# Tile transitions of a linear-attention layer with a low-rank FFN: other places and another order for the side work between U1 and V2

## What was changed

Where side work of the tile transition is stored and when it is done.

The next tile's x r gets eight places (HF; the eighth lies in the first place of `mc`), so that GpSimd makes seven of them ahead of the norm's sums and the eighth after `d` block 30; ScalarE and VectorE split all eight in one run. In the V1/U2 groups the weight parts are made a unit earlier in the stream. VectorE applies the first norm to one feature group in each of the eight V1/U2 groups. Key units 11 to 15 go round four PSUM banks. Two one-column activations (`warm`) come ahead of the Ln and the Gelu. The last tile keeps its old places of weight parts within the V1/U2 groups.

```diff
+HF = (4, 5, 7, 8, 9, 10, 11, 12)
+def qk_bank(t, i):
+    return (3, 2, 1, 0, 3)[i - EARLY - 8] if t > 0 and i >= EARLY + 8 else 2 + i % 2
...
+        at("t12", 512, F32, R2 + 32768)
...
             def h_scale(t, k0, k1):
-                rbuf, hf, ring = (3, 0, 2) if t == 0 else (6, 8, 4)
+                rbuf = 3 if t == 0 else 6
...
-                    if kc >= ring:
-                        gp.wait_ge(*on("h_c", t, kc - ring))
-                    gp.tensor_tensor(tmp(hf + kc % ring), xa(t, kc), tmp(rbuf), ALU.mult).then_inc(*up("hf", t, kc))
+                    if t == 0 and kc >= 2:
+                        gp.wait_ge(*on("h_c", t, kc - 2))
+                    gp.tensor_tensor(tmp(kc % 2 if t == 0 else HF[kc]), xa(t, kc), tmp(rbuf), ALU.mult).then_inc(*up("hf", t, kc))
...
                 if t + 1 < NT:
-                    h_scale(t + 1, 0, 4)
-                sums((1, t), t)
-                if t + 1 < NT:
-                    h_scale(t + 1, 4, KC)
+                    h_scale(t + 1, 0, KC - 1)
+                    sums((1, t), t, 1, KC - 1)
+                    gp.wait_ge(*on("used", POS[t, "d", 30]))
+                    h_scale(t + 1, KC - 1, KC)
+                    sums((1, t), t, KC - 1, KC)
+                else:
+                    sums((1, t), t)
...
             def qk_unit(t, i):
-                bank = 2 + i % 2
+                bank = qk_bank(t, i)
...  VectorE, last MLP blocks and U1
-                        ahead(n + LEADD - 1)
+                        ahead(n + LEADD - (oc < KC - 1))
...
                 if t + 1 < NT:
-                    for kc in range(4):
+                    for kc in range(KC):
                         h_part(t + 1, kc)
+                ln_var((1, t))
                 ahead(POS[t, "u1", 1] + LEADD)
-                ln_var((1, t))
-                if t + 1 < NT:
-                    for kc in range(4, KC):
-                        h_part(t + 1, kc)
                 ln_mr((1, t))
...
-                ahead(POS[t, "v1", 0] + 1)
+                ahead(POS[t, "v1", 0] + (2 if t + 1 < NT else 1))
...  VectorE, V1/U2 groups
                     if oc % 4 == 0:
-                        ahead(POS[t, "u2", g])
-                    if oc % 4 == 2:
-                        ahead(POS[t, "u2", g] + 1)
-                    kc = oc // 2
-                    if oc < 16 and oc % 2 == 0:
-                        if kc == 0:
+                        if g == 0:
                             v.wait_ge(*on("ln_sum", (1, t), KC - 1))
                             v.wait_ge(*on("z_c", t, KC - 1))
-                        v.tensor_tensor(xa(t, kc), xa(t, kc), tmp(4), ALU.mult).then_inc(*up("z_r", t, kc))
-                    elif oc < 16:
-                        v.wait_ge(*on("z_r", t, kc))
-                        v.tensor_tensor(xa(t, kc), xa(t, kc), tmp(5), ALU.subtract).then_inc(*up("z_ln", t, kc))
-                    if t + 1 < NT and oc % 4 == 3:
-                        ahead(POS[t, "u2", g] + 2)
-                        if g < 7 and (EARLY + g) % 2 == 1:
-                            qk_ev(t + 1, EARLY + g)
-                if t + 1 == NT:
-                    ahead(NBLK)
+                        v.tensor_tensor(xa(t, g), xa(t, g), tmp(4), ALU.mult).then_inc(*up("z_r", t, g))
+                    if oc % 4 == 2:
+                        v.wait_ge(*on("z_r", t, g))
+                        v.tensor_tensor(xa(t, g), xa(t, g), tmp(5), ALU.subtract).then_inc(*up("z_ln", t, g))
+                    if t + 1 < NT:
+                        if oc % 4 == 1:
+                            ahead(POS[t, "u2", g] + 2)
+                        if oc % 4 == 3:
+                            ahead(POS[t, "u2", g] + 4)
+                            if g < 7 and (EARLY + g) % 2 == 1:
+                                qk_ev(t + 1, EARLY + g)
+                    else:
+                        if oc % 4 == 0:
+                            ahead(POS[t, "u2", g])
+                        if oc % 4 == 2:
+                            ahead(POS[t, "u2", g] + 1)
...  VectorE, V2
-                    if oc in (2, 6):
-                        ahead(POS[t, "v2", oc // 4] + LEADD)
+                    if oc in (1, 3, 5):
+                        ahead(POS[t, "v2", 0] + 3 + oc // 2)
...  ScalarE
+            def warm(function):
+                s.activation(sb["lr"][:, 0:1], eps, function)
...
             def ln_mean(key):
                 s.wait_ge(*on("ln_mm", key, 0))
+                if key[0] == 1 and key[1] + 1 < NT:
+                    s.wait_ge(*on("h_c", key[1] + 1, 2))
...
+                            if oc == 0:
+                                warm(AF.Ln)
...
                 if t + 1 < NT:
-                    for kc in range(4):
+                    for kc in range(KC):
                         h_part(t + 1, kc)
-                ahead(POS[t, "u1", 1] + LEAD)
+                ahead(POS[t, "u1", 1] + LEAD - 1)
                 ln_mean((1, t))
-                if t + 1 < NT:
-                    for kc in range(4, KC):
-                        h_part(t + 1, kc)
                 ln_rsqrt((1, t))
...
+                warm(AF.Gelu_apprx_tanh)
+                ahead(POS[t, "v1", 0] + (2 if t + 1 < NT else 1))
                 if t + 1 < NT:
                     qk_ev(t + 1, 2)
-                ahead(POS[t, "v1", 0] + 1)
                 for oc in range(IC):
                     g = oc // 4
-                    if oc % 4 == 0:
-                        ahead(POS[t, "u2", g])
-                    if oc % 4 == 2:
-                        ahead(POS[t, "u2", g] + 1)
+                    if t + 1 < NT:
+                        if oc % 4 == 2:
+                            ahead(POS[t, "u2", g] + 2)
+                    else:
+                        if oc % 4 == 0:
+                            ahead(POS[t, "u2", g])
+                        if oc % 4 == 2:
+                            ahead(POS[t, "u2", g] + 1)
...
                     if t + 1 < NT and oc % 4 == 3:
-                        ahead(POS[t, "u2", g] + 2)
+                        ahead(POS[t, "u2", g] + 4)
...
                 if t + 1 < NT:
+                    ahead(POS[t, "v2", 0] + 3)
                     qk_ev(t + 1, EARLY + 7)
                 for oc in range(KC):
-                    if oc in (2, 6):
-                        ahead(POS[t, "v2", oc // 4] + LEAD)
+                    if oc in (1, 2, 4, 5):
+                        ahead(POS[t, "v2", 0] + (0, 4, 5, 0, 6, 7)[oc])
```

More of the change, by code:

```diff
@@ L263, in pool_program, with sums @@
         def pool_program(gp):
-            def sums(key, t):
-                for kc in range(1, KC):
+            def sums(key, t, k0=1, k1=KC):
+                for kc in range(k0, k1):
                     gp.wait_ge(*on("ln_sq", key, kc))
@@ L704, in h_part @@
                 v.wait_ge(*on("h_a", t, kc))
-                v.scalar_tensor_tensor(part("nc", kc), tmp(kc % 2 if t == 0 else 8 + kc % 4), sb["g1x"][:, kc:kc + 1], part("na", kc).bitcast(F32),
+                v.scalar_tensor_tensor(part("nc", kc), tmp(kc % 2 if t == 0 else HF[kc]), sb["g1x"][:, kc:kc + 1], part("na", kc).bitcast(F32),
                                        ALU.mult, ALU.subtract).then_inc(*up("h_c", t, kc))
@@ L718, in qk_ev @@
                 v.wait_ge(*on("used", POS[(t,) + QK[i]]))
-                v.tensor_copy(part(QK[i][0], i % 8), ps[2 + i % 2][:, :]).then_inc(*up("qk_dve", t, i))
+                v.tensor_copy(part(QK[i][0], i % 8), ps[qk_bank(t, i)][:, :]).then_inc(*up("qk_dve", t, i))
             v.wait_ge(*on("iota", 1))
@@ L1000, in h_part @@
                     s.wait_ge(*on("used", POS[t - 1, "d", 31]))
-                split(part("na", kc), tmp(kc % 2 if t == 0 else 8 + kc % 4), ("h_a", t, kc), sb["g1a"][:, kc:kc + 1])
+                split(part("na", kc), tmp(kc % 2 if t == 0 else HF[kc]), ("h_a", t, kc), sb["g1a"][:, kc:kc + 1])
             def ln_squares(key, t, kc):
@@ L1018, in qk_ev @@
                 s.wait_ge(*on("used", POS[(t,) + QK[i]]))
-                s.activation(part(QK[i][0], i % 8), ps[2 + i % 2][:, :], AF.Copy).then_inc(*up("qk_act", t, i))
+                s.activation(part(QK[i][0], i % 8), ps[qk_bank(t, i)][:, :], AF.Copy).then_inc(*up("qk_act", t, i))
             s.wait_ge(*on("consts"))
@@ L1124, in act_program @@
                         n = POS[t, "d", half * 16 + oc * 2 + 1]
-                        ahead(n + LEAD - 1)
+                        ahead(n + LEAD - (oc < KC - 1))
                         if half == 1:
+                            if oc == 0:
+                                warm(AF.Ln)
                             s.wait_ge(*on("z", t, 1, oc))
```

## The computation

```python
# B, T, D = 2, 8192, 1024; 8 heads of 128; INTER 4096; RANK 256; float32
def attn(x):                                        # linear attention + gated MLP
    h = rmsnorm(x, attn_norm_w)
    q, k, v = h @ Wq, h @ Wk, h @ Wv
    o = rmsnorm(causal_linear_attention(q, k, v), out_norm_w)   # chunks of 128, running state S
    x = x + o @ Wo
    h = rmsnorm(x, mlp_norm_w)
    return x + (silu(h @ Wgate) * (h @ Wup)) @ Wdown
def ffn(x):                                         # low rank
    P = x @ U1                                      # 1024 -> 256
    H = gelu(P @ V1 + b1)                           # 256 -> 4096
    return (H @ U2) @ V2 + b2                       # 4096 -> 256 -> 1024
x = layernorm(x + attn(x))
x = layernorm(x + ffn(x))
```

## Where the time went without the edit

| what | value |
|---|---|
| time, median of 3 runs | 2890.61 us (2873.71 to 3123.38) |
| the profiled execution's own time | 2879.39 us |
| its span on the slowest core | 2877.9 us (cores: 2862.9 to 2877.9) |
| TensorE matmul busy | 2701.5 us, 94% |
| VectorE busy | 1754.6 us, 61% |
| ScalarE busy | 1309.0 us, 45% |
| GpSimd busy | 693.0 us, 24% |
| granted TensorE clock, mean of the cores | 0.959 to 0.975 |
| chain that ended last | TensorE 84%, VectorE 6%, issue 4%, ScalarE 3%, GpSimd 1% |

### Its profile

The page is one execution under the profiler, slowest core; times in us unless marked ns, Lnnn a source line. Parts: engine busy times, 40 slices in busy tenths (PEclk is TensorE's granted clock), DMA queues, the critical chain, the costliest instruction groups (busy, mean ns, idle before and its releaser), DMA issues.

```text
span 2877.9 us, 37819 instructions; the slowest of 8 cores (2862.9 to 2877.9 us)
## 1 busy us (share of the span) xinstructions
PE 2701.5 (94%) x12316; PEld 2228.0 (77%) x12316; DVE 1754.6 (61%) x2001; ACT 1309.0 (45%) x1785; POOL 693.0 (24%) x484
## 2 busy tenths in 40 slices
PE   7898999999998999999998899999989899999974
PEld 6787878888886778888886787888867788888863
DVE  6675355664667666555567666655576656545676
ACT  6453144543445545434444535434455545434453
POOL 0000300322132062341150152231240333101313
PEclk9878999999999999999998999999999999999997
DMA  6331341454443342454452333544433334444421
GB/s 191 99 101 45 95 146 59 146 176 140 146 147 103 125 136 80 144 176 140 146 146 96 125 118 103 176 144 145 144 124 110 121 93 146 146 145 143 144 102 52
DMA packets 98223, 364.25 MB, mean 127 GB/s; under 512 B 11248, under 2 KB 11248, under 8 KB 97520
## 3 DMA queue, kind: packets, MB, share of 16 engines
q1 hardware_dynamic: 95472, 353.44, 39.1%
q0 software_dynamic: 2560, 8.39, 0.7%
HBM read 353.40 MB, written 8.39 MB: 126 GB/s over the span
## 4 chain that ended last, share of the span: by engine, by line
PE 84%; DVE 6%; issue 4%; ACT 3%; POOL 1%; DMA 0%; DVEq 0%; ACTq 0%; SPq 0%; POOLq 0%
PE ps L377 30%; PE ps L378 30%; PE ps L515 7%; PE ps L458 2%; PE ps L456 2%; DVE rd L696 2%; PE ps L649 1%; PE ps L650 1%; PE ps L560 1%; PE ps L561 1%; PE ps L498 1%; PE ps L499 1%; PE ps L469 1%; PE ps L506 1%; PE ps L659 1%
## 5 line engine op out<-in xcount | busy, mean ns | idle before, releaser
L696 DVE SCALAR_TENSOR_TENSOR rd<-rb,rr 128x1024 fp32r<-128x1024 f32 x600 | 833.6, 1403 | 59.2 <-ACT rb L985 59.1
L377 PE MATMUL ps<-ha,rb 128*128 128x512 f32 x2112 | 823.3, 390 | 0.0
L378 PE MATMUL ps<-hc,rd 128*128 128x512 f32 x2112 | 821.6, 389 | 0.0
L985 ACT ACTIVATE rb<-rr 128x1024 fp32r<-128x1024 f32 x600 | 624.2, 1049 | 326.8 <-DMA rr<-wall 247.8
L377 PEld LDWEIGHTS ps<-ha,rb 128*128 128x128 f32 x2112 | 396.5, 188 | 83.2 <-issue 1.0
L378 PEld LDWEIGHTS ps<-hc,rd 128*128 128x128 f32 x2112 | 396.4, 188 | 83.2 <-issue 1.0
L377 PE MATMUL ps<-ma,rb 128*128 128x512 f32 x1024 | 399.6, 390 | 0.0
L378 PE MATMUL ps<-mc,rd 128*128 128x512 f32 x1024 | 398.4, 389 | 0.0
L336 POOL TENSOR_TENSOR t<-t,t 128x512 f32<-128x512 f32 x128 | 180.9, 1413 | 858.9 <-ACT t L1119 858.9
L377 PE MATMUL ps<-na,rb 128*128 128x512 f32 x512 | 216.8, 423 | 54.1 <-DVE rd L696 32.2
L515 PE MATMUL ps<-gb 128*128 128x512 f32 (+3 forms) x576 | 209.5, 377 | 31.3 <-DVE ge L752 31.3
(11 more groups left out here) (155 smaller groups left out, 3997.9 us busy)
## 6 DMA issues: line engine op xcount, KB each, us to landing
rr<-wall SPq DMA_DIRECT2D x610, 512.0 KB, 3.9
xst<-xp SPq DMA_DIRECT2D x48, 512.0 KB, 3.8
x<-xt SPq DMA_DIRECT2D x4, 2048.0 KB, 10.5
y<-x POOLq DMA_DIRECT2D x32, 256.0 KB, 3.5
vec<-vecs SPq DMA_DIRECT2D x1, 28.5 KB, 1.9
```

Source lines behind the costliest of these rows:

```text
L377: pe.matmul(ps[bank][:, :], slot("rb", n, kc * 128, 128), fa(kc), start=start and kc == k0, stop=False)
L378: last = pe.matmul(ps[bank][:, :], slot("rd", n, kc * 128, 128), fc(kc), start=False, stop=stop and kc == k1 - 1)
L696: v.scalar_tensor_tensor(slot("rd", i), slot("rb", i).bitcast(F32), -(T - 1), slot("rr", i), ALU.mult, ALU.add).then_inc(*up("wd", i))
L985: s.activation(slot("rb", i), slot("rr", i), AF.Copy, scale=1.0 / T).then_inc(*up("wb", i))
```

## On the chip

Faster: a run takes 3.4% less time than it did.

The changed kernel takes 2800.9 us (median of four runs, 2783.4 to 2859.23). The ratio to the kernel before is 0.9658, with a 95% interval of 0.9596 to 0.972: faster by 3.4%, about 99 us from a time near 2883 us (81 to 116 us by the interval).

A forecast was written before the change was run, and what follows sets the result against it. TensorE bounds the kernel, waiting for parts VectorE makes late; 22 us a transition (66 us in three) plus about 3 us in the last tile, from a typical 2883 us, give about 2815 us, range 2788 to 2848.

The forecast's parts named there:

- Up to V1, 8 us a transition: First gap, before V1 begins: seven scaled groups of x made ahead take GpSimd out, about 8 us back, clock included.
- The groups, 11 of 15 us a transition: V1/U2 groups: weight parts a unit early and norm over eight groups give VectorE slack, about 11 of 15 us back.
- Around V2, 3 us a transition: Around V2: only about 3 of 9 us back, because GpSimd's sums then gate the second norm's statistics sooner.
- The last tile, 3 us from preloaded tables: Last tile: about 3 us gained, mostly from preloaded tables.
- The feared way: Groups: ScalarE and VectorE stand before late weight blocks, 24 groups lose 3 us each, about 2950 us; over 2% slower 0.02.

## Review

### Why the prediction was right

**The main cause.** The change is faster mainly because the weight parts in the V1/U2 groups, the remainders of the query and key units among them, are made a unit sooner; that is about 16 of some 30 us a transition. In the kernel before the remainders stood in VectorE's program behind the last split of a group, and TensorE waited for them seven times in a transition, 10.6 us, with the granted clock at 0.95 to 0.97 over the eight groups. With this one reordering put into the kernel before, the groups went from 104.6 to 105.6 us down to 89.0 us in each of three tiles and the whole kernel to 0.984 of its time; with it taken out of the changed kernel, the groups took 100 to 102 us and the kernel 0.982 instead of 0.966.

**The sum.** The forecast was 22 us a transition and 3 us in the last tile, 69 us from 2883 us. The stages gave 30 us a transition and a loss in the last tile, 87 us together on the two cores compared. So the sum was low by about 8 us a transition, and part of its nearness to the measured 2800.9 us is luck: the changed kernel's executions spread from 2783.4 us upwards, and the ratio of 0.9658, applied to 2883 us, gives 2784 us, 4 us below the range of 2788 to 2848 us.

**Where the kernel was bound.** The forecast took TensorE to be held up by parts that VectorE makes late. That was right: every wait that it counted in the first transition (10.6 us for weight remainders, 5.4 us for the next tile's split x, 2.5 us for V2's second block) is absent from the first transition of the changed kernel, and the span fell by 87.3 us with the same matmuls.

**Up to V1, 8 us a transition.** Forecast from making seven scaled groups of x ahead of the norm's sums; measured 8.5, 8.3 and 8.0 us, and by medians of the cores 7.2, 7.6 and 7.7 us. With the old four places and their order put back, 7 us of it were lost again and the same 5.4 us of waiting came back. The rest, at most about 1 us, was not tried by itself.

**The groups, 11 of 15 us a transition: the mis-sized term.** Measured 17.1, 17.1 and 15.5 us. The forecast counted its 15 us in a window that ended 19.6 us ahead of V2, and kept back more than a quarter of them without naming what would take it. Nothing did: the groups hold 1.2 us without a matmul, at a clock of 1.00, and 10.8 of the first tile's 17.0 us are closed gaps while 6.2 us are clock. The forecast put the gain down to the weight order and to the norm's spread over eight groups together. The spread's half of the reason was wrong: with the norm back in four groups and the new weight order the stretch took 88.4 us, as with the spread. Only with the old weight order was the spread worth anything, about 2 us a tile.

**Around V2, 3 us a transition.** Measured 5.4 us. The forecast held that GpSimd's sums would then gate the second norm. They do, and the trace shows it (a wait of 2.9 us that the kernel before did not have in its transitions), but more came back ahead of it than was forecast: 2.4 us of closed gaps and 3.1 us of clock, which went from 0.91 to 1.00. The old banks and order put back cost about 3 us a tile; the other 2.4 us may go with V2's second block, made in the last group now, which the kernel before waited 2.5 us for. That this block's earlier place is worth them was not tried by itself.

**The last tile, 3 us from preloaded tables: wrong in sign.** No row of the kernel before stood behind this term. The last tile lost 3.3 us on the two cores compared and 1.5 us by medians of the cores. The load ahead of the Ln (ScalarE's table, preloaded now) is gone from ScalarE's chain, but two weight remainders now stand in VectorE's program between the norm's variance and its product and take its place. VectorE's rows of the last tile, after (start us, us) with the product at line 727:

```profile
2657.89 0.69 DVE L723 TENSOR_TENSOR t<-ps,t 128x512 f32<-128x512 f32 x1 [4.99 <-PE ps L422]
2658.49 2.35 DVE L708 SCALAR_TENSOR_TENSOR rd<-rb,rr 128x1024 fp32r<-128x1024 f32 x2
2660.76 0.68 DVE L727 TENSOR_TENSOR t<-t,t 128x512 f32<-128x512 f32 x1
```

From the variance's end (2658.58) the product starts 2.18 us later; before, with the table load, it was 2.92 us. Only 0.8 us were won up to V1. Then the groups took 2.5 us more (1.9 us by medians). The description of the change says that the last tile keeps its old places of weight parts; on VectorE it does not, since they moved behind the norm's pieces, and that is the cause. With them ahead of the norm's pieces again the last tile's groups took 72.0 and 72.8 us in two kernels, with the norm spread and not spread; with them behind, 75.9 and 76.1 us. TensorE's waits for V1's weight remainders there, with the parts behind (the changed kernel, core 6) and ahead (norm spread as well, core 1):

```profile
PE ps L661 <- DVE rd L708: 9.5, 6, 1.6
PE ps L661 <- DVE rd L708: 5.9, 6, 1.0
```

V2 to the end was 1.5 us longer on the two cores compared, but it ranges from 47.0 to 48.1 us over the cores before and from 47.6 to 48.6 us after, so little of this is shown to be the change's.

**The feared way.** The forecast named asking further ahead as the danger, since ScalarE and VectorE would stand in order before blocks still on their way. They do. ScalarE's and VectorE's waits in the groups of the changed kernel (core 6, 897.6 to 986.2 us; `rr<-wall` is the load of a block):

```profile
ACT rb L995 <- DMA rr<-wall: 16.2, 14, 2.5
...
DVE rd L708 <- ACT rb L995: 12.1, 8, 2.1
```

ScalarE stood 16.2 us before landing weights, where it stood 3.0 us in the kernel before. It cost TensorE next to nothing: without a matmul it stood 1.2 us in all. Six of ScalarE's seven longest waits come at a group's end, while TensorE works on a query or key unit whose parts are ready: one of 2.0 us ended at 915.26 us, inside a unit that TensorE ran from 913.15 to 916.77 us.

### What to carry to other kernels

In a helper engine's program, a part that the bound engine needs next belongs ahead of work that is needed later; the trace names such a case as short waits for one tile, repeated once per group. Moving those parts by one unit brought about 16 of 105 us a tile. Levelling the helper's load over the groups brought nothing once that was done, and about 2 us a tile where it was not. Try each part of a bundle alone and in pairs: here one was worth about half the gain, one nothing beside it, and the new order in the last tile's groups cost 3 to 4 us against the old one.

### What the runs showed of the hardware

**The same seven waits went with different clocks.** With the same seven waits of 10.6 us in the groups, the granted clock over the first tile's groups was 0.95 in the kernel before (core 2, 93.65 us busy; 0.97 on core 0) and 0.98 in the changed kernel with the old weight order and the old norm (core 0, 91.12 us busy; 0.98 on every core). In the next two tiles it was 0.95 in the one and 0.97 to 1.00 in the other. In the kernel before, TensorE had stood 5 us inside the first query unit, at a mean clock of 0.88 over the stage up to V1 (core 2; 0.94 on core 1); in the other kernel that gap was closed and the Gelu's table was there already. With that gap in place and the groups' waits gone, the groups ran at 1.00. So the first gap alone left the clock over the groups at 1.00, the groups' waits alone at 0.97 to 1.00, and both together gave 0.95 to 0.97; what makes the difference is left open, since the kernels differ in more than these gaps. At the two levels a matmul of 128x512 follows the one before it by 0.23 and 0.43 us. The Trainium skill, "TensorE: Matmul & The Clock Gate" (What's actually happening), says that activity releases a throttle between two levels, 1.2 and 2.4 GHz; the two spacings, a factor of 1.9 apart, agree with the two levels.

**A table switch cost 1.3 us here.** The load ahead of the Ln took 1.28 us in the kernel before, and from the variance's end to the Ln's start went 1.38 us; with the table there already it was 0.09 us. The Trainium skill, "ScalarE: Activation LUTs" (What ACT_TABLE_LOAD costs), gives the load as about 1.28 us, which agrees, and a switch as 2.66 us with a drain, which this place does not show. ScalarE had stood idle for 0.62 us ahead of that load, but a busy engine made no difference: the load ahead of the last tile's Gelu in the changed kernel began 0.02 us behind the instruction before it, took 1.28 us, and the next one began 0.01 us later. The measurement decides.

**A weight remainder took 2.3 us beside GpSimd and 1.2 us without.** In the last down projections, with GpSimd adding at the same time, one remainder of 128x1024 took 2.32 us on VectorE; in the groups, with GpSimd idle, 1.22 us. The Trainium skill, "SBUF — State Buffer" (Who interferes with whom), says that a VectorE instruction with two SBUF inputs contends with a GpSimd instruction that reads SBUF; the remainder reads two such inputs, `rb` and `rr`, and the two times agree with it.
